# Attention on one Trainium2 core: value products and sums issued in fuller runs

## Chip, cores and metric

One core of a Trainium2 chip runs the whole program. The metric is the device time of one execution in microseconds. The time before is the median of three runs, 3506.79 us (3504.61 to 3517.21).

## What is computed

A transformer block in fp32 on x of shape (4, 2048, 512): layer norm, then causal attention with 16 heads of 32 channels, and beside it a gated feed-forward part, both added to x. The part that the change touches is the attention of the reference:

```python
scores = jnp.einsum('bhqd,bhkd->bhqk', q, k)
scores = jnp.where(causal, scores, -jnp.inf)
attn = jax.nn.softmax(scores / np.sqrt(HEAD_DIM), axis=-1)
ctx = jnp.einsum('bhqk,bhkd->bhqd', attn, v)
```

## The kernel before

Three stages follow each other: `project_and_ffn` (projections and the feed-forward part), `attention`, and `project_out`. Only `attention` is changed.

`attention` works on 16 groups (4 batch entries by 4 groups of 4 heads). A group has four units j = 0 to 3, each a block of 512 queries for the 4 heads. Unit j runs over its 4 (j + 1) key tiles of 128 keys, one tile per *step*, so a group has 4 + 8 + 12 + 16 = 40 steps and the stage has 640. The last four steps of a unit are diagonal: their key tile sees only 512, 384, 256 or 128 of the queries.

In a step TensorE does for each of the 4 heads a *score* product (`scores`, L887, plus on the diagonal a masking product, L893) into one of 3 banks `scores_t`. ScalarE takes the exponential of it into one of 7 buffers `probs` (L770). After each score comes one *check* product (`entry`, L873) of a later unit into one of another 3 banks. VectorE reduces a check to row maxima (full blocks at L820, cut diagonal blocks at L825), because softmax subtracts the maximum. A few entries transpose the finished maxima (L865, L812). The planner lists `PLACES` tell after which head each entry is issued, one per head.

After head 1 of step x TensorE issues a *run*: the value product `weigh` of step x - 1 (L911, into `o_ps`), and in some steps a sum `total` (L921, into `s_ps`). Each is a *quad*: four matmuls side by side, each into 32 of the 128 output partitions (`side_by_side`, L901; a quad leaves eight records in the trace). A sum runs over a *segment*: two steps, or on the diagonal two and the last four, whose exponentials GpSimd has added up in the buffer of the first (L749). GpSimd waits before the first of these adds until the value product has read that buffer (L745). The sum is issued `SUM_AT` = 3 steps after its segment's last step.

When a unit has ended, ScalarE copies `o_ps` to SBUF (L790) and later `s_ps` (L796). The first value product of the next unit waits for that copy (L910), and the first sum waits likewise (L918). VectorE inverts the sums in four pieces, 5, 7, 8 and 9 steps after the unit's end (L848), GpSimd multiplies (L760), and SP stores. All engines follow one order by step number x, written out in Python; each engine's queue is served in order. `until` (L591 to L597) plans which of the 7 buffers a step takes and which step's release ScalarE waits for.

Of the kernel before, what the change touches and what calls it, by code (L numbers as in the profile page):

```python
# [12 lines left out]
P = 128  # L13
# [4 lines left out]
BLK = 512  # L18
NB = T // BLK
ET = D // P  # L20
TT = BLK // P
# [488 lines left out]
def attention(nc, q_hi, q_lo, k_hi, k_lo, v_all, ctx_t):  # L510
# [5 lines left out]
    NX_STEP = NG * NSTEP  # L516
# [20 lines left out]
    for g in range(NG):  # L537
        for j in range(NB):
            tiles = unit_tiles(j)
# [9 lines left out]
    for _, row in rows_due:  # L549
        add_entry(row)  # L550
# [17 lines left out]
    def step(x):  # L568
        g, n = divmod(x, NSTEP)
        j = max(j for j in range(NB) if S0[j] <= n)  # L570
        return g, j, n - S0[j], n

    def unit_ended(x):
        if not 0 <= x < NX_STEP:
            return None
        g, j, kt, n = step(x)
        return g * NB + j if kt == STEPS[j] - 1 else None
# [6 lines left out]
    SEG = [[(g * NSTEP + S0[j] + kt) for kt in seg] for g in range(NG) for j in range(NB) for seg in segments(j)]  # L584
    SEG_OF = {x: s for s, seg in enumerate(SEG) for x in seg}
    ADD_OF = {}
    for x in range(NX_STEP):
        if x != SEG[SEG_OF[x]][0]:
            ADD_OF[x] = len(ADD_OF)
    SUM_AT = 3  # L590
    BUF, HELD_BY, until = [], [], [(0, None)] * NPR  # L591
    for x in range(NX_STEP):
        slot = min(range(NPR), key=lambda s: until[s][0])
        seg = SEG[SEG_OF[x]]
        BUF.append(slot)
        HELD_BY.append(until[slot][1])
        until[slot] = (seg[-1] + SUM_AT + 1 if x == seg[0] else x + 3, x)  # L597

    END = NX_STEP + NORM_AT + 2

    with ExitStack() as ctx:
# [3 lines left out]
        def sem(name):  # L605
            return ctx.enter_context(nc.semaphore(name))
# [35 lines left out]
        pv_done = sem("pv_done")  # L642
        tile_added = sem("tile_added")
        sm_done = sem("sum_done")
# [5 lines left out]
        with nc.Block() as block:  # L650
# [112 lines left out]
            @block.scalar  # L763
            def _(act):
                def exponentials(x, heads):
                    g, j, kt, n = step(x)
                    col = max(kt - j * TT, 0) * P
                    for h in heads:
                        act.wait_ge(qk_done, x * HG + h + 1)
                        nc.scalar.activation(pr[BUF[x]][:, h, col:], sT[(x * HG + h) % NS][:, col:],  # L770
                                             ACT.Exp, scale=SCALE).then_inc(ex_done, 1)

                for x in range(NX_STEP + 4):
                    if x < NX_STEP:
                        before = HELD_BY[x]
                        if before in ADD_OF:

                            act.wait_ge(tile_added, ADD_OF[before] + 1)
                            act.wait_ge(pv_done, before + 1)
                        elif before is not None:  # L780

                            act.wait_ge(sm_done, SEG_OF[before] + 1)
                        exponentials(x, (0, 1))

                    u = unit_ended(x - 1)
                    if u is not None:
                        if u >= 2:
                            act.wait_ge(on_done, u - 1)
                        act.wait_ge(pv_done, x)
                        nc.scalar.activation(o_sb[u % 2][:], o_ps[:], ACT.Copy).then_inc(o_cp, 1)  # L790
                    if x < NX_STEP:
                        exponentials(x, (2, 3))
                    u = unit_ended(x - 3)
                    if u is not None:
                        act.wait_ge(sm_done, SEG_OF[x - 3] + 1)
                        nc.scalar.activation(s_sb[u % 2][:], s_ps[:], ACT.Copy).then_inc(s_cp, 1)  # L796

            @block.vector
# [51 lines left out]
            @block.tensor  # L850
            def _(pe):
                pe.wait_ge(cst, 5)

                def entry(e):
                    dst = mx[e % NX]
                    if e >= NX:
                        if len(ENTRY[e - NX]) == 2:
                            og, oj = ENTRY[e - NX]
                            pe.wait_ge(row_done, og * NB + oj + 1)
                        else:  # L860
                            pe.wait_ge(mx_freed, TAKEN[e - NX])
                    g, j = ENTRY[e][:2]
                    if len(ENTRY[e]) == 2:
                        pe.wait_ge(neg_done, g * NB + j + 1)
                        nc.tensor.transpose(dst[0:HG * TT, 0:P], m_neg[j % 2][:], ident[:]).then_inc(mm_done, 1)  # L865
                        return
                    h, r, c = ENTRY[e][2:]
                    if e in BEGINS:
                        pe.wait_ge(kv_ld[g % 2][j], (g // 2 + 1) * 64)
                        b = g * NB + j  # L870
                        pe.wait_ge(q_ld[b % NQ], (b // NQ + 1) * 48)
                    w = BLK if c < j else max((r + 1) * P, 2 * P)
                    nc.tensor.matmul(dst[:, 0:w], qs[(g * NB + j) % NQ][0:QK_ROWS, h, r * P:(r + 1) * P],  # L873
                                     ks[g % 2][0:QK_ROWS, h, c * BLK:c * BLK + w], start=True, stop=True)\
                        .then_inc(mm_done, 1)

                def scores(x, h):
                    g, j, kt, n = step(x)
                    q = x * HG + h
                    dst = sT[q % NS]  # L880
                    if kt == 0 and h == 0:
                        pe.wait_ge(m_ld[j], (g + 1) * (HG * 16))
                    if q >= NS:

                        pe.wait_ge(ex_done, q - NS + 1)
                    col = min(max(kt - j * TT, 0) * P, BLK - 2 * P)
                    last = nc.tensor.matmul(dst[:, col:], ks[g % 2][0:QK_ROWS + 1, h, kt * P:(kt + 1) * P],  # L887
                                            qs[(g * NB + j) % NQ][0:QK_ROWS + 1, h, col:],
                                            start=True, stop=True)
                    if kt >= j * TT:  # L890

                        d = (kt - j * TT) * P
                        last = nc.tensor.matmul(dst[:, d:d + P], ident_b[:], tri_b[:], start=False, stop=True,  # L893
                                                skip_group_check=True)
                    last.then_inc(qk_done, 1)

                def side_by_side(dst, x, lhs, first, last):
                    g, j, kt, n = step(x)
                    col = max(kt - j * TT, 0) * P
                    for h in range(HG):  # L900
                        done = nc.tensor.matmul(dst[h * HD:(h + 1) * HD, col:], lhs[h], pr[BUF[x]][:, h, col:],  # L901
                                                start=first, stop=last)
                    return done

                def weigh(x):
                    g, j, kt, n = step(x)
                    pe.wait_ge(ex_done, (x + 1) * HG)
                    if kt == 0 and x > 0:

                        pe.wait_ge(o_cp, g * NB + j)  # L910
                    side_by_side(o_ps, x, [vs[g % 2][:, kt, h * HD:(h + 1) * HD] for h in range(HG)],  # L911
                                 kt == 0, kt == STEPS[j] - 1).then_inc(pv_done, 1)

                def total(s):
                    seg = SEG[s]
                    g, j, kt, n = step(seg[0])
                    if kt == 0 and s > 0:
                        pe.wait_ge(s_cp, g * NB + j)  # L918

                    pe.wait_ge(tile_added, ADD_OF[seg[-1]] + 1)  # L920
                    side_by_side(s_ps, seg[0], [ones[:]] * HG, kt == 0, unit_ended(seg[-1]) is not None)\  # L921
                        .then_inc(sm_done, 1)

                for e in range(N_BEFORE):
                    entry(e)
                pe.wait_ge(one_rows, 2)
                for x in range(NX_STEP + 4):
                    for h in range(HG):
                        if x < NX_STEP:
                            scores(x, h)  # L930
                            for e in PLACES[x * HG + h]:
                                entry(e)
                        if h == 1:
                            if 1 <= x < NX_STEP + 1:
                                weigh(x - 1)
                            s = SEG_OF.get(x - SUM_AT)
                            if s is not None and SEG[s][-1] == x - SUM_AT:
                                total(s)


# [177 lines left out]
```

## Time and profile before

| | before |
|---|---|
| median of the runs | 3506.79 us |
| the profiled execution | 3502.68 us, its span 3501.0 us |
| mean granted TensorE clock | 0.988 of full |
| busy, share of the span: TensorE, its weight loads | 97%, 60% |
| VectorE, ScalarE, GpSimd | 66%, 50%, 56% |

The span runs from the first to the last instruction of the core. Busy is the time covered by the records of an engine. Matmuls are pipelined and their records overlap: one that lasts 0.40 us can be followed by the next after 0.23 us. So the start of a matmul tells more than its length. In a line of the timeline a bracket gives the idle time of the engine before it and what ended that; in the other views the idle time stands behind the last bar.

### The profile page before, as it was taken

Reading aid. Unit: us, or ns where it says so; the run is one execution under the profiler, and the core shown is the slowest. Engines: PE = TensorE matmul, PEld = TensorE weight load, DVE = VectorE, ACT = ScalarE, POOL = GpSimd, SP = SyncE. Lnnn points to the kernel's source line nnn. Section 1 sums busy time; section 2 is a strip of 40 time slices with the busy share of each in tenths; the row PEclk is TensorE's granted clock in tenths of the full one; section 3 lists DMA queues with packets and bytes.
Section 4 is the critical chain, followed back from the end, with each engine's and each line's share of the span. In section 5 each row is a group of like instructions: output and inputs, shape, how many; then the busy total and the mean of one; then the engine's idle time right before and its main releaser. Section 6 shows DMA issues by size and latency. Waiting matters only on the chain. (4 is left out here: it accounts for less than half of the span.)

```text
span 3501.0 us, 51040 instructions
## 1 busy us (share of the span) xinstructions
PE 3396.4 (97%) x18640; PEld 2095.0 (60%) x18640; DVE 2300.8 (66%) x4925; ACT 1734.1 (50%) x3363; POOL 1951.9 (56%) x709
## 2 busy tenths in 40 slices
PE   7999999999999799999999999999999999999699
PEld 6887887887887344544554554554554554554287
DVE  6554555555455687787787787787787787786122
ACT  4333333333333156666666666666666666666421
POOL 1212121211122377787787777777787787787743
PEclk9999999999999699999999999999999999999899
DMA  5343234333423723313313313313313313300277
GB/s 159 109 136 94 85 118 130 91 90 117 128 88 94 145 54 73 80 43 73 82 40 73 82 40 73 82 40 73 83 40 73 83 40 73 82 19 10 81 264 253
DMA packets 219739, 314.50 MB, mean 90 GB/s; under 512 B 17632, under 2 KB 84192, under 8 KB 219488
## 3 DMA queue, kind: packets, MB, share of 16 engines
q1 hardware_dynamic: 211040, 294.46, 31.6%
q10 hardware_dynamic: 8448, 16.78, 1.3%
q8 instruction: 147, 2.41, 0.3%
q14 instruction: 104, 0.85, 0.1%
HBM read 176.43 MB, written 134.22 MB: 89 GB/s over the span
## 5 line engine op out<-in xcount | busy, mean ns | idle before, releaser
L749 POOL TENSOR_TENSOR probs<-probs 128x2048 f32<-128x2048 f32 (+3 forms) x432 | 1556.6, 3605 | 507.5 <-ACT probs L770 484.6
L770 ACT ACTIVATE probs<-scores_t 128x512 f32<-128x512 f32 (+3 forms) x2560 | 1229.3, 535 | 858.6 <-PE scores_t L887 449.2
L820 DVE TENSOR_REDUCE m_part<-scores 128x1 f32<-128x512 f32 x1536 | 953.5, 681 | 210.0 <-PE scores L873 206.0
L873 PE MATMUL scores<-k_stack,q_stack 96*128 96x512 f32 (+2 forms) x2560 | 1035.6, 409 | 34.8 <-DMA v_group<-v_all 18.6
L887 PE MATMUL scores_t<-q_stack,k_stack 97*128 97x512 f32 (+2 forms) x2560 | 1005.1, 398 | 10.8 <-ACT probs L770 6.0
L887 PEld LDWEIGHTS scores_t<-q_stack,k_stack 97*128 97x128 f32 x2560 | 484.8, 190 | 538.9 <-ACT probs L770 271.5
L825 DVE CUSTOM_DVE_ANT_0 junk<-scores,tri 128x128 f32<-128x128 f32 (+3 forms) x1024 | 466.1, 488 | 224.4 <-PE scores L873 208.5
L901 PE MATMUL o_ps<-probs,v_group 128*32 128x512 f32 (+3 forms) x5120 | 600.9, 541 | 0.4 <-ACT probs L770 0.4
L873 PEld LDWEIGHTS scores<-k_stack,q_stack 96*128 96x128 f32 x2560 | 502.0, 197 | 116.3 <-DVE m_part L820 42.4
L210 POOL TENSOR_TENSOR x_block<-x_block,bias 128x512 f32<-128x512 f32 x68 | 137.6, 2051 | 625.6 <-DVE xn L328 625.6
L464 PE MATMUL ring<-a_hi,w_hi 128*128 128x512 f32 x768 | 305.0, 397 | 7.1 <-DVE f_out L438 3.0
L464 PE MATMUL ring<-a_lo,w_hi 128*128 128x512 f32 x768 | 304.0, 396 | 0.0
L464 PE MATMUL ring<-a_hi,w_lo 128*128 128x512 f32 x768 | 303.9, 396 | 0.0
L848 DVE RECIPROCAL s_sb<-s_sb 128x128 f32<-128x128 f32 x256 | 238.2, 938 | 70.6 <-ACT s_sb L796 70.6
L264 ACT ACTIVATE st_hi<-ring 128x512 fp32r<-128x512 f32 x128 | 76.2, 599 | 347.2 <-PE ring L464 342.5
L221 POOL TENSOR_TENSOR f_out<-f_out,x_block 128x512 f32<-128x512 f32 x64 | 82.0, 1294 | 290.2 <-DVE f_out L438 289.9
L893 PE MATMUL scores_t<-tri_b,ident_b 128*128 128x128 bf16 x1024 | 237.6, 232 | 0.0
L901 PE MATMUL s_ps<-probs,ones 128*32 128x512 f32 x1664 | 217.5, 594 | 8.3 <-POOL probs L749 8.3
L464 PE MATMUL ring<-w_hi,b_hi 128*128 128x512 f32 x512 | 206.8, 404 | 2.1 <-DVE st_lo L355 2.1
L464 PE MATMUL ring<-w_hi,b_lo 128*128 128x512 f32 x512 | 202.4, 395 | 0.0
L464 PE MATMUL ring<-w_lo,b_hi 128*128 128x512 f32 x512 | 202.3, 395 | 0.0
L901 PEld LDWEIGHTS o_ps<-probs,v_group 128*32 128x32 f32 x5120 | 100.7, 108 | 164.4 <-issue 96.9
(86 smaller groups left out, 3290.4 us busy)
## 6 DMA issues: line engine op xcount, KB each, us to landing
q_stack<-q_hi SPq DMA_DIRECT2D x128, 256.0 KB, 4.5
k_stack<-k_hi SPq DMA_DIRECT2D x128, 256.0 KB, 6.2
x_block<-in_x SPq DMA_DIRECT2D x17, 1024.0 KB, 6.5
q_hi<-st_hi SPq DMA_DIRECT2D x64, 256.0 KB, 2.6
q_lo<-st_lo SPq DMA_DIRECT2D x64, 256.0 KB, 3.3
k_hi<-st_hi SPq DMA_DIRECT2D x64, 256.0 KB, 3.5
k_lo<-st_lo SPq DMA_DIRECT2D x64, 256.0 KB, 4.3
v_all<-v_st SPq DMA_DIRECT2D x64, 256.0 KB, 2.3
```

Source lines behind the costliest of these rows:

```text
L210: nc.gpsimd.tensor_tensor(buf[:, t, :], buf[:, t, :], bias[:], ALU.add).then_inc(res_done, 1)
L221: nc.gpsimd.tensor_tensor(f_out[c % 2][:], f_out[c % 2][:], xb[blk % 2][:, t, :], ALU.add).then_inc(part_done, 1)
L464: last = nc.tensor.matmul(out[:], lhs, rhs, start=(k == 0), stop=(k == len(pairs) - 1))
L749: nc.gpsimd.tensor_tensor(acc[:, :, col:], acc[:, :, col:], tile[:, :, col:], ALU.add)\
L770: nc.scalar.activation(pr[BUF[x]][:, h, col:], sT[(x * HG + h) % NS][:, col:], ACT.Exp, scale=SCALE).then_inc(ex_done, 1)
L820: nc.vector.tensor_reduce(dst, mx[s][:], AX_X, ALU.max).then_inc(mx_freed, 1)
L825: nc.vector.tensor_tensor_reduce(out=junk[s][:, 0:w], in0=mx[s][:, 0:w], in1=tri[:, BLK - w:BLK], scale=1.0, scalar=MASKED, op0=ALU.add, o ...
L848: nc.vector.reciprocal(sums, sums).then_inc(rc_done, 1)
L873: nc.tensor.matmul(dst[:, 0:w], qs[(g * NB + j) % NQ][0:QK_ROWS, h, r * P:(r + 1) * P], ks[g % 2][0:QK_ROWS, h, c * BLK:c * BLK + w], star ...
L887: last = nc.tensor.matmul(dst[:, col:], ks[g % 2][0:QK_ROWS + 1, h, kt * P:(kt + 1) * P], qs[(g * NB + j) % NQ][0:QK_ROWS + 1, h, col:], s ...
L893: last = nc.tensor.matmul(dst[:, d:d + P], ident_b[:], tri_b[:], start=False, stop=True, skip_group_check=True)
L901: done = nc.tensor.matmul(dst[h * HD:(h + 1) * HD, col:], lhs[h], pr[BUF[x]][:, h, col:], start=first, stop=last)
```

## The change

Runs are now planned ahead. At step x the planner collects the value products that are due (of steps before x) until their widths make 1024 columns, and then sums that are due (their segment ended 3 or more steps ago) while the width is below 1024. If what it has is narrower than 896 columns, nothing is issued in this step and all of it waits for a later one. `VALUES_AT` and `SUMS_AT` hold the result. TensorE and ScalarE follow these lists: ScalarE copies `o_ps` and `s_ps` in the step whose run ends the unit. The buffers' planning takes the new steps of the last reading. Place in the step (after head 1), products, waits, checks, and the orders of VectorE, GpSimd and SP are as before.

```diff
-    SUM_AT = 3
+    SUM_AT, RUN = 3, 2 * BLK
+    VALUES_AT, SUMS_AT, PV_STEP, SUM_STEP = {}, {}, {}, {}
+    pv, total_of = 0, 0
+    for x in range(NX_STEP + SUM_AT + 3):
+        tiles, sums, width = [], [], 0
+        while pv < min(x, NX_STEP) and width < RUN:
+            g, j, kt, n = step(pv)
+            tiles.append(pv)
+            width += BLK - max(kt - j * TT, 0) * P
+            pv += 1
+        while total_of < len(SEG) and SEG[total_of][-1] + SUM_AT <= x and width < RUN:
+            sums.append(total_of)
+            width += BLK
+            total_of += 1
+        if width < RUN - P and x < NX_STEP:
+            pv, total_of = pv - len(tiles), total_of - len(sums)
+            continue
+        VALUES_AT[x], SUMS_AT[x] = tiles, sums
+        for y in tiles:
+            PV_STEP[y] = x
+        for s in sums:
+            SUM_STEP[s] = x
...
-        until[slot] = (seg[-1] + SUM_AT + 1 if x == seg[0] else x + 3, x)
+        until[slot] = (SUM_STEP[SEG_OF[x]] + 1 if x == seg[0] else max(PV_STEP[x] + 1, x + 3), x)
...
-                    u = unit_ended(x - 1)
-                    if u is not None:
+                    for y in VALUES_AT.get(x, []):
+                        u = unit_ended(y)
+                        if u is None:
+                            continue
                         if u >= 2:
                             act.wait_ge(on_done, u - 1)
-                        act.wait_ge(pv_done, x)
+                        act.wait_ge(pv_done, y + 1)
                         nc.scalar.activation(o_sb[u % 2][:], o_ps[:], ACT.Copy).then_inc(o_cp, 1)
...
                         if h == 1:
-                            if 1 <= x < NX_STEP + 1:
-                                weigh(x - 1)
-                            s = SEG_OF.get(x - SUM_AT)
-                            if s is not None and SEG[s][-1] == x - SUM_AT:
+                            for y in VALUES_AT.get(x, []):
+                                weigh(y)
+                            for s in SUMS_AT.get(x, []):
                                 total(s)
```

## Rows read from the trace of the kernel before

**Rows 1.** Busy time by stretch (columns as headed), the attention stage.
```profile
core 0: us, PE busy (x) PEld busy (x) DVE busy (x) ACT busy (x) POOL busy (x), PEclk, DMA share, GB/s
...
1179.00:3290.00 2111.00, 2086.22 (x12943) 1047.03 (x12943) 1636.23 (x3890) 1283.34 (x2687) 1627.54 (x493) 1.00 0.26 61
```
**Rows 2.** Timeline (start us, length us, engine, line), TensorE, two full steps.
```profile
2425.30 0.50 PE L887 MATMUL scores_t<-q_stack,k_stack 97*128 97x512 f32 x1
2425.64 0.39 PE L873 MATMUL scores<-k_stack,q_stack 96*128 96x512 f32 x1
...
2427.36 1.06 PE L901 MATMUL o_ps<-probs,v_group 128*32 128x512 f32 x8
2428.24 1.04 PE L901 MATMUL s_ps<-probs,ones 128*32 128x512 f32 x8
2429.22 0.50 PE L887 MATMUL scores_t<-q_stack,k_stack 97*128 97x512 f32 x1
...
2431.29 1.07 PE L901 MATMUL o_ps<-probs,v_group 128*32 128x512 f32 x8
2432.28 0.50 PE L887 MATMUL scores_t<-q_stack,k_stack 97*128 97x512 f32 x1
```
**Rows 3.** Timeline, VectorE, the four checks of the first of these steps.
```profile
2426.07 2.49 DVE L820 TENSOR_REDUCE m_part<-scores 128x1 f32<-128x512 f32 x4 [0.47 <-PE scores L873]
```
**Rows 4.** Timeline, VectorE, steps 9 to 13 of a group, reciprocals included.
```profile
2283.52 0.56 DVE L825 CUSTOM_DVE_ANT_0 junk<-scores,tri 128x384 f32<-128x384 f32 x1 [1.24 <-PE scores L873]
...
2288.76 0.95 DVE L848 RECIPROCAL s_sb<-s_sb 128x128 f32<-128x128 f32 x1
2289.62 2.41 DVE L820 TENSOR_REDUCE m_part<-scores 128x1 f32<-128x512 f32 x4
2291.95 0.94 DVE L848 RECIPROCAL s_sb<-s_sb 128x128 f32<-128x128 f32 x1
2292.81 2.41 DVE L820 TENSOR_REDUCE m_part<-scores 128x1 f32<-128x512 f32 x4
```
**Rows 5.** Groups by form, cut checks of one group of heads, 2143 to 2274 us.
```profile
L825 DVE CUSTOM_DVE_ANT_0 junk<-scores,tri 128x384 f32<-128x384 f32 x16 | 8.1, 555 | 2.8 <-PE scores L873 2.7
...
L825 DVE CUSTOM_DVE_ANT_0 junk<-scores,tri 128x256 f32<-128x256 f32 x16 | 6.5, 424 | 5.4 <-PE scores L873 4.8 <-issue 0.3
...
L825 DVE CUSTOM_DVE_ANT_0 junk<-scores,tri 128x128 f32<-128x128 f32 x16 | 4.4, 287 | 3.3 <-PE scores L873 2.8
```
**Rows 6.** Timeline, TensorE, steps 12 and 13 of the same group.
```profile
2289.63 0.40 PE L887 MATMUL scores_t<-q_stack,k_stack 97*128 97x512 f32 x1
2290.30 0.49 PE L873 MATMUL scores<-k_stack,q_stack 96*128 96x512 f32 x1 [0.27 <-DVE m_part L820]
...
2292.36 0.40 PE L873 MATMUL scores<-k_stack,q_stack 96*128 96x512 f32 x1
2292.95 0.50 PE L887 MATMUL scores_t<-q_stack,k_stack 97*128 97x512 f32 x1 [0.19 <-ACT probs L770]
2293.49 0.50 PE L873 MATMUL scores<-k_stack,q_stack 96*128 96x512 f32 x1
2293.92 1.07 PE L901 MATMUL o_ps<-probs,v_group 128*32 128x512 f32 x8
```
**Rows 7.** Timeline, TensorE, the last value product of a unit.
```profile
2382.58 0.42 PE L901 MATMUL o_ps<-probs,v_group 128*32 128x128 f32 x8
```
**Rows 8.** Timeline, ScalarE, the copy after it.
```profile
2383.14 0.60 ACT L790 ACTIVATE o_sb<-o_ps 128x512 f32<-128x512 f32 x1
2383.63 2.09 ACT L770 ACTIVATE probs<-scores_t 128x512 f32<-128x512 f32 x4
```
**Rows 9.** Timeline, GpSimd, the longest chain of adds in a group.
```profile
2277.61 12.93 POOL L749 TENSOR_TENSOR probs<-probs 128x2048 f32<-128x2048 f32 x3 [2.40 <-ACT probs L770]
2290.50 1.28 POOL L760 TENSOR_TENSOR o_norm<-o_sb,s_sb 128x512 f32<-128x512 f32 x1
2291.74 3.79 POOL L749 TENSOR_TENSOR probs<-probs 128x1024 f32<-128x1024 f32 x2
```

More of the change, by code:

```diff
@@ L771, in exponentials @@
                                              ACT.Exp, scale=SCALE).then_inc(ex_done, 1)
-                for x in range(NX_STEP + 4):
+                for x in range(END):
                     if x < NX_STEP:
@@ L792, in _ @@
                         exponentials(x, (2, 3))
-                    u = unit_ended(x - 3)
-                    if u is not None:
-                        act.wait_ge(sm_done, SEG_OF[x - 3] + 1)
+                    for s in SUMS_AT.get(x, []):
+                        u = unit_ended(SEG[s][-1])
+                        if u is None:
+                            continue
+                        act.wait_ge(sm_done, s + 1)
                         nc.scalar.activation(s_sb[u % 2][:], s_ps[:], ACT.Copy).then_inc(s_cp, 1)
@@ L926, in _ @@
                 pe.wait_ge(one_rows, 2)
-                for x in range(NX_STEP + 4):
+                for x in range(END):
                     for h in range(HG):
@@ L933, in _ @@
                         if h == 1:
-                            if 1 <= x < NX_STEP + 1:
-                                weigh(x - 1)
-                            s = SEG_OF.get(x - SUM_AT)
-                            if s is not None and SEG[s][-1] == x - SUM_AT:
+                            for y in VALUES_AT.get(x, []):
+                                weigh(y)
+                            for s in SUMS_AT.get(x, []):
                                 total(s)
```

## The prediction

> **What bounds the kernel now.** I read first the busy time by stage. In the attention stage (1179 to 3290 us) TensorE is busy for 2086 of 2111 us at the full clock, VectorE for 1636, GpSimd for 1628 and ScalarE for 1283 [rows 1]. So TensorE sets the end there, and the change touches only its order of work and waits tied to it. The other two stages are not edited. Next I read TensorE's timeline over two steps of one width, to price a run [rows 2], then VectorE's timeline [rows 3, 4], because it sits next to TensorE in that stage with three PSUM banks between them, and TensorE's timeline at the same place [rows 6].
>
> One group (40 steps, 160 heads, four units) takes 130.4 us, sixteen of them follow each other, and the kernel's own order repeats with that period. I work out one group and multiply by 16. A step's number below is its place in the group (0 to 39).
>
> **What a run costs.** From the first score after a run to the first after the next it takes 3.06 us with one quad (2429.22 to 2432.28) and 3.92 us with two (2425.30 to 2429.22) [rows 2]. The second quad costs 0.86 to 0.87 (2427.36 to 2428.24, a little more with the way out). Eight other matmuls at 0.234 us make 1.87. So a run costs 3.06 - 1.87 - 0.87 = 0.32 us beyond its quads, part on the way in and part on the way out (the first score after it is followed after 0.34 instead of 0.23 us). I take 0.31.
>
> **What the change removes.** Following the new loop over one group: runs stand at steps 1, 2, 5, 6, 8, 9, 13, 14, 16, 17, 18, 20, 21, 25, 26, 28, 29, 30, 32, 33, 34, 36, 37. These are 23 in place of 40, and 369 in place of 641 in all. The quads stay the same: 640 values and 208 sums. Saved: 17 x 0.31 = 5.3 us per group, 84 us in all. The Trainium skill, page TensorEngine Tiling (Array Packing), section Key Properties, says that changing the tiling mode drains TensorE; by that rule alone the change is worth these 84 us, and it appears as the first rival below.
>
> **What it adds, first: VectorE no longer gets the pause.** Between runs TensorE issues one score and one check (the row-maximum product, L873) per head, 0.468 us. VectorE takes a full check every 0.60 us (four in 2.49 us, the last one 0.68 long) [rows 3], a cut one in about its duration less 0.08 [rows 5], and each of the 16 reciprocals of a group in 0.86 (2288.76 to 2289.62) [rows 4]. TensorE may be three checks ahead, by the three banks. Today a run of 0.5 to 2 us after every fourth head lets VectorE catch up. After the change there are stretches of 8, 12 and 16 heads without a run. The check of head k can start no earlier than 0.92 + (VectorE's work on checks 0 to k-3 and the reciprocals among them). The 0.92 is 0.34 from the first score to its check, 0.44 to VectorE's start (2425.64 to 2426.07 or 2426.08) [rows 2, 3], 0.08 for the last one's longer duration, and 0.05 for the release. Unhindered it would start at about 0.34 + 0.47 k; heads with masks and narrower products take 0.41 to 0.6.
>
> This sum can be tried on today's kernel. In steps 9 to 13 VectorE works without a pause from 2283.52 to 2295.2, three reciprocals included [rows 4], and TensorE waits 0.43 us ahead of the check at 2290.30, 0.35 ahead of the score at 2292.95 and 0.3 at 2293.49 [rows 6]. That is 1.1 us; the formula gives 10.85 against 9.6 us, 1.25. So the formula holds within 0.2 us, and no run placed inside such a stretch costs anything today.
>
> The stretches after the change, each with VectorE's earliest time for the last check, TensorE's own, and the wait in us:
> steps 2 to 5 (12 heads, one reciprocal): 7.35, 5.8, 1.55; 6 to 8 (8, one reciprocal): 4.4, 3.35, 1.05; 9 to 13 (16, three reciprocals): 10.85, 7.35, 3.5; 14 to 16 (8): 3.9, 3.6, 0.3; 18 to 20 (8, one): 4.25, 3.55, 0.7; 21 to 25 (16, none, narrow checks): 6.85, 6.8, 0.05; 26 to 28 (8): 0.3; 30 to 32 (8, one and the transposed maxima): 4.95, 3.75, 1.2; 34 to 36 (8): 0.15; 37 to 41 (16, none): 8.7, 8.0, 0.7.
> An example: 30 to 32 has two checks (1.2), four checks, a reciprocal and the maxima (3.45), two checks (1.2), less the last three (1.8), which is 4.05, and 0.92 makes 4.95. The thirteen stretches of four heads wait for nothing, since three checks fit in the banks. Sum 9.5 us, against 1.8 today (0.55 in step 5, 1.1 in 12 and 13, 0.15 elsewhere): 7.7 us more per group. In 9 to 13 the meaning is plain: three runs of 2.24 us in all lay where TensorE had to wait anyhow; their quads now come behind it, and their entry and exit bring nothing.
>
> **Second: a wait for ScalarE inside a run.** At steps 1, 5, 13 and 25 the run holds the last value products of a unit and the first of the next one. The latter wait (L910) until ScalarE has copied o_ps. Today a whole step lies between the two, and the copy (L790) costs TensorE nothing. In the row, the copy starts 0.56 us after the start of the last quad (2382.58 to 2383.14) and takes 0.60 [rows 7, 8]; the next quad would otherwise start 0.22 after it. So TensorE stands 0.56 + 0.60 - 0.22 = 0.94 us. ScalarE has by then finished the exponentials of heads 0 and 1 of the step, because TensorE waited for VectorE just before. Queued behind the waiting quad are the rest of the run and all scores, nothing else can fill in. 4 x 0.94 = 3.8 us per group. From below it costs nothing if the copy were ready, which this order excludes; from above 1.5 us each if ScalarE is an exponential late.
>
> **What costs nothing.** GpSimd's add of a segment's second tile waits (L745) for the value product of the first, which now comes up to a step later. Its longest chain, from the add at 2277.61, takes 17.9 us until the last narrow add ends at 2295.53 [rows 9]. After the change it starts once the first quad of step 8's run is done, and the sum that needs it stands in step 14, 21.3 us after (an estimate: the rest of three runs 5.7 us, six steps of scores and checks at about 1.87 us 11.2, waits 4.4). Spare: 3.4 us, but only while the waits for VectorE are there. ScalarE's exponentials follow each other every 0.49 us (four in 2.09, the last 0.60) [rows 8], so it keeps up with 0.47 within the three banks. The buffers (7) are planned so that each one's last reader is issued at least one step before it is refilled. SP's queue gets no new wait: the stores stay tied to the same steps.
>
> **The sum.** Per group -5.3 + 7.7 + 3.8 = +6.2 us, times 16 = +99 us. On the profiled execution (span 3501.0, time 3502.7) that is 3602; the median of the runs is 4 us higher, so I take 3604 us, 2.8% slower. For this case alone the range is 3570 to 3640: the stretches may be off by 2 us per group (the largest, 9 to 13, was 0.15 too high when tried on today's order), the copies by 0.3 us each.
>
> **Rivals.** (1) *The entry and exit decide and the waits are hidden.* If VectorE had more slack than the formula says, only the copy remains: 3507 - 84 + 61 = 3484 us; with both hidden 3423. Against it: the wait rows in steps 12 and 13 of today's kernel, which appear with runs still between. This is the other side, faster. The same skill page, section PSUM Bottleneck, speaks for the forecast: tiling speeds up TensorE but not the emptying of PSUM. (2) *Half cover.* VectorE recovers more than I count, because in narrow steps TensorE's pitch is itself up to 0.6 us: half the new waits vanish, -5.3 + 3.9 + 3.5 = +2.1 per group, +34, 3541 us. (3) *GpSimd becomes the late one.* Its adds start up to a step later behind L745; if the chain is 3 us longer than counted, the sums in steps 2, 14 and 26 wait for it (L920), 1 to 2 us each, +4 per group, +64 on the forecast: 3668 us. For it: GpSimd is busy for 77% [rows 1]; against it: the 3.4 us to spare. It decides from a chain over 21.3 us. (4) *The change does not do what it says.* The run list above comes out of the code, so this has almost no chance. A fifth outcome is a balance near zero, with the waits at 5.3.
>
> **Chances.** Forecast (3570 to 3640) 0.60; half cover (3524 to 3570) 0.15; GpSimd or more waits (above 3640) 0.11; near zero 0.05; faster 0.09 (copy alone 0.06, both hidden 0.03). A measurement of this kernel can tell about 0.5% from no change. Slower 0.86, same 0.05, faster 0.09. The range 3535 to 3655 leaves out rival 1, the balance near zero and the upper half of rival 3.
>
> **What would show it.** Right: TensorE's idle time in the stage grows from 25 to over 120 us (its records overlap and hide some 0.15 us of each wait), with most of it ended by VectorE's checks (L820, L825) and some 60 us by ScalarE's copy (L790), 64 times about 0.9 us; the period of a group is 136 to 137 us; the step from a run of two to the next with four heads stays 3.9 us. Wrong: if the idle time ended by VectorE stays under 30 us, the banks hold more than I count; if the adds (L749) end waits of s_ps, it is rival 3; if the copy ends no wait, my reading of L910 is wrong.

## The result: 3.7% slower

The changed kernel takes 3640.47 us (median of 4 runs, 3638.17 to 3644.53) against 3507.92 us for the kernel before in the same session. The ratio is 1.037, 95% interval 1.0347 to 1.0392. The forecast was 3604 us in a range of 3535 to 3655. The direction and the range held; the loss is 133 us where I had summed 99. The narrower range given for the forecast's own case, 3570 to 3640 us, was missed by half a microsecond: the result falls into the outcome "GpSimd or more waits (above 3640)", which had a chance of 0.11.

The page of the profiled execution (span 3642.8 us), parts 1 and 5, the groups that answer to those of before:

```profile
span 3642.8 us, 51040 instructions
...
PE 3442.3 (94%) x18640; PEld 2138.1 (59%) x18640; DVE 2283.7 (63%) x4925; ACT 1740.2 (48%) x3363; POOL 1950.0 (54%) x709
...
L771 POOL TENSOR_TENSOR probs<-probs 128x2048 f32<-128x2048 f32 (+3 forms) x432 | 1554.7, 3600 | 648.2 <-PE o_ps L927 331.9
...
L899 PE MATMUL scores<-k_stack,q_stack 96*128 96x512 f32 (+2 forms) x2560 | 1077.0, 426 | 73.7 <-DVE m_part L846 33.2
...
L927 PE MATMUL o_ps<-probs,v_group 128*32 128x512 f32 (+3 forms) x5120 | 574.5, 552 | 54.9 <-ACT o_sb L814 54.9
```

The instructions are the same in number. What is new stands behind the last bars: TensorE idles 54.9 us in front of value products, all of it for ScalarE's copy of `o_ps`, and 73.7 us in front of checks (34.8 before; some 19 us of either are one wait for a DMA).

Busy time by stretch, the attention stage (columns as in [rows 1]) and two pieces of it of equal length:

```profile
1179.00:3425.00 2246.00, 2125.99 (x12906) 1086.44 (x12906) 1618.74 (x3890) 1286.73 (x2678) 1620.70 (x492) 0.97 0.25 58
...
1942.00:1958.00 16.00, 13.78 (x69) 7.40 (x72) 11.42 (x24) 7.52 (x16) 11.06 (x6) 0.79 0.27 67
2215.00:2231.00 16.00, 12.85 (x87) 6.54 (x90) 12.42 (x31) 8.06 (x19) 14.81 (x6) 1.00 0.17 48
```

Against [rows 1] TensorE's idle time in the stage went from 25 to 120 us, and the granted clock from 1.00 to 0.97. The waits by pair, whole run (us in total, times, longest):

```profile
PEld scores L899 <- DVE m_part L846: 116.0, 271, 1.1
PE o_ps L927 <- ACT o_sb L814: 54.9, 63, 1.1
PE scores L899 <- DVE m_part L846: 33.2, 58, 0.7
```

In the kernel before the first of these pairs was 42.4 us in 83 waits, the third 11.4 in 36, and the second didn't exist. And the place worked out in the prediction, steps 9 to 13 of a group, TensorE's timeline:

```profile
2216.83 0.44 PE L913 MATMUL scores_t<-q_stack,k_stack 97*128 97x384 f32 x1
...
2221.19 0.50 PE L899 MATMUL scores<-k_stack,q_stack 96*128 96x512 f32 x1 [0.66 <-DVE m_part L851]
2221.53 0.28 PE L913 MATMUL scores_t<-q_stack,k_stack 97*128 97x256 f32 x1
...
2224.44 0.50 PE L899 MATMUL scores<-k_stack,q_stack 96*128 96x512 f32 x1 [0.69 <-DVE m_part L846]
...
2227.63 0.49 PE L899 MATMUL scores<-k_stack,q_stack 96*128 96x512 f32 x1 [0.67 <-DVE m_part L846]
2228.05 1.50 PE L927 MATMUL o_ps<-probs,v_group 128*32 128x384 f32 x24
2230.70 1.07 PE L927 MATMUL o_ps<-probs,v_group 128*32 128x512 f32 x8 [1.14 <-ACT o_sb L814]
2231.70 0.50 PE L913 MATMUL scores_t<-q_stack,k_stack 97*128 97x512 f32 x1
```

From the first score to the last check it is 2227.63 - 2216.83 = 10.80 us; the prediction's formula gave 10.85. VectorE works through that stretch without a pause, as it did before [rows 4]:

```profile
2222.89 0.95 DVE L874 RECIPROCAL s_sb<-s_sb 128x128 f32<-128x128 f32 x1
2223.75 2.42 DVE L846 TENSOR_REDUCE m_part<-scores 128x1 f32<-128x512 f32 x4
2226.08 0.94 DVE L874 RECIPROCAL s_sb<-s_sb 128x128 f32<-128x128 f32 x1
2226.94 2.42 DVE L846 TENSOR_REDUCE m_part<-scores 128x1 f32<-128x512 f32 x4
2232.47 0.69 DVE L846 TENSOR_REDUCE m_part<-scores 128x1 f32<-128x512 f32 x1 [3.11 <-PE scores L899]
```

Then it idles 3.11 us, while TensorE does the four quads that used to lie inside its work. The copy inside the run, ScalarE's timeline:

```profile
2229.96 0.60 ACT L814 ACTIVATE o_sb<-o_ps 128x512 f32<-128x512 f32 x1 [2.37 <-PE o_ps L927]
```

The run starts at 2228.05 and its first three quads (768 columns, 0.87 us per 512) are done being issued at about 2229.36; the fourth starts at 2230.70. TensorE stands 1.34 us. This is the longest of these waits: the bracket has 1.14 us, and the mean of the 63 is 54.9 / 63 = 0.87. The usual case, from the same step two groups later, TensorE's timeline:

```profile
2508.91 1.50 PE L927 MATMUL o_ps<-probs,v_group 128*32 128x384 f32 x24
2511.28 1.07 PE L927 MATMUL o_ps<-probs,v_group 128*32 128x512 f32 x8 [0.87 <-ACT o_sb L814]
2512.28 0.50 PE L913 MATMUL scores_t<-q_stack,k_stack 97*128 97x512 f32 x1
```

Here the fourth quad comes 2.37 us after the first where the widths alone give 1.31, so TensorE stands 1.06 us.

A group (first score of a group to the first of the next) takes 137.1 to 137.5 us where the clock stays full, for example 2181.18 to 2318.66, and 138.6 to 140.4 in nine of the ten groups in which it falls (the tenth, in which it fell for 3.4 us, took 137.4); before it was 130.4.

### The profile page after: what moved, and what is told of

Its sections match the earlier page's. It is cut to its first block and busy times, and to the rows that moved or that the text cites. A ratio compares the mean times of both kernels' runs of the same rounds, so it can differ in the third digit from the quotient of the medians.

```text
span 3642.8 us, 51040 instructions
## 1 busy us (share of the span) xinstructions
PE 3442.3 (94%) x18640; PEld 2138.1 (59%) x18640; DVE 2283.7 (63%) x4925; ACT 1740.2 (48%) x3363; POOL 1950.0 (54%) x709
## 5 line engine op out<-in xcount | busy, mean ns | idle before, releaser
L771 POOL TENSOR_TENSOR probs<-probs 128x2048 f32<-128x2048 f32 (+3 forms) x432 | 1554.7, 3600 | 648.2 <-PE o_ps L927 331.9
L846 DVE TENSOR_REDUCE m_part<-scores 128x1 f32<-128x512 f32 x1536 | 949.6, 679 | 358.3 <-PE scores L899 354.7
L899 PE MATMUL scores<-k_stack,q_stack 96*128 96x512 f32 (+2 forms) x2560 | 1077.0, 426 | 73.7 <-DVE m_part L846 33.2
L913 PEld LDWEIGHTS scores_t<-q_stack,k_stack 97*128 97x128 f32 x2560 | 494.1, 193 | 409.1 <-issue 320.5
L927 PE MATMUL o_ps<-probs,v_group 128*32 128x512 f32 (+3 forms) x5120 | 574.5, 552 | 54.9 <-ACT o_sb L814 54.9
L851 DVE CUSTOM_DVE_ANT_0 junk<-scores,tri 128x128 f32<-128x128 f32 (+3 forms) x1024 | 457.9, 485 | 225.5 <-PE scores L899 213.3
L210 POOL TENSOR_TENSOR x_block<-x_block,bias 128x512 f32<-128x512 f32 x68 | 137.5, 2050 | 626.5 <-DVE xn L328 626.5
L927 PEld LDWEIGHTS o_ps<-probs,v_group 128*32 128x32 f32 x5120 | 126.6, 111 | 259.7 <-issue 179.0
```

Source lines behind the costliest of these rows:

```text
L210: nc.gpsimd.tensor_tensor(buf[:, t, :], buf[:, t, :], bias[:], ALU.add).then_inc(res_done, 1)
L771: nc.gpsimd.tensor_tensor(acc[:, :, col:], acc[:, :, col:], tile[:, :, col:], ALU.add)\
L846: nc.vector.tensor_reduce(dst, mx[s][:], AX_X, ALU.max).then_inc(mx_freed, 1)
L851: nc.vector.tensor_tensor_reduce(out=junk[s][:, 0:w], in0=mx[s][:, 0:w], in1=tri[:, BLK - w:BLK], scale=1.0, scalar=MASKED, op0=ALU.add, o ...
```

## The experiments

All times are medians; the ratio is to the kernel before on the same chip, which took 3505.7 to 3507.9 us each time. "A group" is the typical time of one group in the profiled execution. e4, e6, e7 and e9 leave out part of the maxima, e9 part of the exponentials too, so they do not compute the reference; they are there to tell who sets the pace.

| label | time, us | ratio, 95% interval | a group, us |
|---|---|---|---|
| e1_no_mix | 3510.0 | 1.0007 (0.9998 to 1.0017) | 130.5 |
| e2_recip_in_runs | 3549.1 | 1.0123 (1.0108 to 1.0138) | 132.7 |
| e3_no_mix_recip | 3502.1 | 0.9987 (0.9977 to 0.9996) | 130.0 |
| e4_light_after | 3541.7 | 1.0102 (1.0085 to 1.0119) | 132.7 |
| e5_first_later | 3561.4 | 1.0153 (1.0139 to 1.0167) | 133.3 |
| e6_light_before | 3475.7 | 0.9914 (0.9898 to 0.9931) | 129.2 |
| e7_light_after_banks | 3734.7 | 1.0652 (1.0634 to 1.0671) | 144.5 |
| e8_before_recip | 3489.0 | 0.9947 (0.9934 to 0.9960) | 129.5 |
| e9_light_checks_exp | 3518.6 | 1.0035 (1.0021 to 1.0049) | 131.4 |
| e10_three_skips | 3480.4 | 0.9927 (0.9913 to 0.9941) | 128.5 |
| e11_before_recip_norm | 3487.4 | 0.9944 (0.9932 to 0.9956) | 129.2 |

### The wait for the copy: e5_first_later

```diff
             SUM_STEP[s] = x
+    for x in sorted(VALUES_AT):
+        y = VALUES_AT[x][-1] if len(VALUES_AT[x]) > 1 else None
+        if y is not None and step(y)[2] == 0 and x + 1 in VALUES_AT:
+            VALUES_AT[x].pop()
+            VALUES_AT[x + 1].insert(0, y)
+            PV_STEP[y] = x + 1
```

> The changed kernel with one thing moved: a unit's first value product leaves the run that ends the unit before (steps 1, 5, 13, 25) and goes to the head of the next run (2, 6, 14, 26), a step later. The same 23 runs per group in the same places, the same stretches; only the wait inside a run for the copy of o_ps is gone. If that wait costs what the changed kernel's trace shows per step over my forecast (about 1.25 us, 64 times), this gives 3640 - 80 = 3560 us. If the stand was also cover in which VectorE caught up, some of it comes back as waits for checks: up to 3590 us. If the copy cost nothing of its own (it would only stand in for waits for VectorE): 3640 us.

Measured 3561.4 us, 79 us less than the changed kernel, with the same runs and stretches. TensorE's timeline in the same place:

```profile
2190.73 0.50 PE L905 MATMUL scores<-k_stack,q_stack 96*128 96x512 f32 x1 [0.66 <-DVE m_part L852]
2191.16 1.50 PE L933 MATMUL o_ps<-probs,v_group 128*32 128x384 f32 x24
2192.59 0.50 PE L919 MATMUL scores_t<-q_stack,k_stack 97*128 97x512 f32 x1
```

The run leaves after 1.43 us, and the quad that moved costs 0.87 in the next; together 2.30 where the changed kernel usually takes 2512.28 - 2508.91 = 3.37. So the stand was worth 1.07 us. The wait for VectorE ahead of the run is still there (0.66). A group at the full clock goes from 137.1 to 133.3 us: 3.8 us, 61 in all, the size of the forecast term. Four stands come to 4.2 or 4.3 us; most of the rest comes back in step 26. It takes 5.14 us, 0.35 more than the 3.92 of the changed kernel and the 0.87 of the quad that moved there, because a value product that comes a step later also starts GpSimd's adds later, and TensorE's weight load for the sum waits for them (1300 to 3200 us):

```profile
PEld s_ps L933 <- POOL probs L777: 14.4, 14, 1.1
```

The rest of the 79 us goes with the low clock, which this kernel shows in two of its middle groups (135.0 and 135.3 us in place of 133.3), while in the changed one it lengthens nine.

### VectorE's share: e2_recip_in_runs, e4_light_after, e6_light_before

e2 places each reciprocal in a step that has a run:

```diff
-    INVERT_AT = (5, 7, 8, 9)
+    INVERT_AT = ((5, 5, 6, 6), (5, 6, 7, 9), (5, 6, 7, 9), (6, 6, 6, 7))
...
-                            for piece in range(TT):
+                            for j, piece in [(j, piece) for j in range(NB) for piece in range(TT)]:
...
-                                u = unit_ended(x - INVERT_AT[piece])
-                                if u is not None:
+                                u = unit_ended(x - INVERT_AT[j][piece])
+                                if u is not None and u % NB == j:
```

> The changed kernel with the 16 reciprocals per group moved on VectorE to steps that have a run (ends + 5, 5, 6, 6 for j = 0; + 5, 6, 7, 9 for j = 1 and 2; + 6, 6, 6, 7 for j = 3), so none lies in a stretch without runs. Nothing else changes. My theory: the waits in the stretches 2 to 5, 6 to 8, 9 to 13, 18 to 20 and 30 to 32 shrink by 0.86 us per reciprocal taken out, about 5.5 us per group (88 us), and the low clock after the longest wait goes as well (26 us): about 3526 us. Rival A (copy) and rival B (GpSimd): within 20 us of 3640.

Measured 3549.1 us, 91 us faster than the changed kernel. So work of VectorE alone, moved by up to three steps and not reduced, takes two thirds of the loss away. That refutes both rivals as the main cause. It is 23 us short of the expected 3526: a group fell by 4.4 us and not 5.5. Its groups 2 to 15 take 132.6 to 133.0 us; none of groups 2 to 16 has a stretch at the low clock.

e4 and e6 make the full checks cheap on VectorE, in the changed kernel and in the one before. They reduce only half of the columns; cut checks and reciprocals stay as they are:

```diff
-                        nc.vector.tensor_reduce(dst, mx[s][:], AX_X, ALU.max).then_inc(mx_freed, 1)
+                        nc.vector.tensor_reduce(dst, mx[s][:, 0:BLK // 2], AX_X, ALU.max).then_inc(mx_freed, 1)
```

> The changed kernel, but the full checks reduce only 256 of their 512 columns on VectorE (the other half of the maxima is left out), so a check takes about 0.35 us in place of 0.60. TensorE's work is the same. My theory: the waits for VectorE fall from 9.5 to about 2 us per group (reciprocals remain), the clock stays full, the copy waits remain: about 3487 us. Rivals A and B: above 3620 us.

> The kernel before with full checks reduced over only 256 of 512 columns (half of the maxima left out), the partner of e4_light_after. My theory: only the 1.8 us per group of waits for VectorE in steps 5, 12 and 13 can go: about 3480 us. Then with light checks the change would cost 3542 - 3480 = 62 us although VectorE hardly counts, which needs a cause beside it: the copies (80 us) and ScalarE in the stretches (about 2 us per group, 35 us) less 84. Rival: VectorE's checks cost the kernel before nothing: 3507 us, and the change costs 35 us with light checks.

e4 gives 3541.7 (expected 3487), e6 gives 3475.7 (expected 3480). With dear checks the change costs 133 us, with cheap ones 66. So half of the loss is VectorE's full checks (and the low clock behind them). The other half isn't free of VectorE: step 11 of e4 takes 3.05 us against 2.24 in e2, where its reciprocal is moved away, and TensorE still waits for cut checks (L851). What else is in it are the copies (61), and a third cost that I had put at nothing. Rows of e4, waits from 1300 to 3200 us:

```profile
PE o_ps L927 <- ACT o_sb L814: 48.9, 56, 1.1
PEld scores_t L913 <- ACT probs L792: 41.2, 155, 0.5
PEld scores L899 <- DVE m_part L851: 38.9, 125, 0.9
```

### ScalarE's share: e7_light_after_banks, e9_light_checks_exp

In e4 the steps 7, 15, 19, 23, 27 and 39, which have no run, take 0.26 to 0.46 us more from first score to first score than their scores and checks take in the kernel before, where no wait stands. e7 is e4 with a bank moved from the checks to the scores:

```diff
-    NX = 3
-    NS = 3
+    NX = 2
+    NS = 4
```

> e4_light_after (changed kernel, light checks) with one PSUM bank moved from the checks (3 to 2) to the scores (3 to 4), so that TensorE can be four scores ahead of ScalarE. If the 0.3 us that every step without a run shows in e4 is ScalarE's pace (0.49 us per exponential and a copy among them, against 0.47 us per head), it goes: about 2 us per group, 3542 - 32 = 3510 us. If it comes from something else it stays, and the lost bank of the checks can only add: 3542 us or more.

It gave 3734.7 us and tells nothing on ScalarE: two banks are too few for the checks even when they are cheap. In its waits (same stretch as above) those for VectorE have grown, and scores no longer wait for ScalarE's exponentials:

```profile
PEld scores L899 <- DVE m_part L846: 150.1, 628, 0.8
PEld scores L899 <- DVE m_part L851: 98.9, 294, 0.9
```

Its one lesson is the price of a check bank, even against one more for the scores: 193 us against e4, a slower clock included (0.965 of full in the mean against 0.984). e9 asks the same question by cheaper exponentials in the full steps, on top of e4 and with the banks as they were:

```diff
                     col = max(kt - j * TT, 0) * P
+                    end = BLK // 2 if kt < j * TT else BLK
...
-                        nc.scalar.activation(pr[BUF[x]][:, h, col:], sT[(x * HG + h) % NS][:, col:],
+                        nc.scalar.activation(pr[BUF[x]][:, h, col:end], sT[(x * HG + h) % NS][:, col:end],
```

> e4_light_after (changed kernel, full checks over 256 of 512 columns) with the exponentials of the full steps also over 256 of 512 columns; the other half of these buffers is set to zero once at the start of the stage (some 20 us more there). Left out are half of the maxima and half of those exponentials; TensorE's work is the same. If the 0.3 us that each step without a run shows in e4 beyond its own work is ScalarE's pace, it goes: a group takes 130.6 us in place of 132.7, about 3542 - 34 + 20 = 3528 us. If it is VectorE, or lies within TensorE, a group stays at 132.7 us and the time at 3560.

A group takes 131.4 us, 1.3 less than in e4 of the 2.1 expected (3518.6 us in all). Step 27 shows it, TensorE's timeline of e4 and then of e9:

```profile
2226.37 0.39 PE L899 MATMUL scores<-k_stack,q_stack 96*128 96x512 f32 x1
2226.81 0.50 PE L913 MATMUL scores_t<-q_stack,k_stack 97*128 97x512 f32 x1
2227.15 0.40 PE L899 MATMUL scores<-k_stack,q_stack 96*128 96x512 f32 x1
```

```profile
2211.32 0.40 PE L903 MATMUL scores<-k_stack,q_stack 96*128 96x512 f32 x1
2211.55 0.40 PE L917 MATMUL scores_t<-q_stack,k_stack 97*128 97x512 f32 x1
2211.79 0.40 PE L903 MATMUL scores<-k_stack,q_stack 96*128 96x512 f32 x1
```

In e4 the score comes 0.44 us after the check and the next check 0.34 after that; in e9 both are 0.23 to 0.24. So in steps 7, 15 and 27 the extra is ScalarE's pace: step 15 lasts 2.19 us in e4 and 1.88 in e9 (medians of groups 2 to 15). It lasts 2.18 in the changed kernel, so this cost stands there too. In steps 19, 23 and 39, where checks are cut (not made cheaper here), the 0.26 to 0.31 us stayed. In 19 the exponentials were made cheaper, so there it isn't ScalarE; in 23 and 39, which are diagonal, they were not, and e9 does not decide.

### Short stretches: e1_no_mix, e3_no_mix_recip

```diff
-        tiles, sums, width = [], [], 0
-        while pv < min(x, NX_STEP) and width < RUN:
+        tiles, sums, width, ended = [], [], 0, False
+        while pv < min(x, NX_STEP) and width < RUN and not ended:
...
+            ended = kt == STEPS[j] - 1
             pv += 1
...
-        if width < RUN - P and x < NX_STEP:
+        if width < RUN - P and not ended and x < NX_STEP:
```

> A run never holds value products of two units: it ends with a unit's last one and is then issued at any width. 26 runs per group in place of 23 (before: 40), no stretch longer than 8 heads. My theory (the change loses to waits for VectorE's checks and to the wait for the copy of o_ps inside a run): the copy wait is gone (61 us), the low-clock stretches too (26 us or more), three more runs cost 0.9 us per group, the waits for VectorE stay about as large (8.5 us per group): about 3545 us. Rival A (the copy wait is all that matters beside the runs): 3640 - 61 + 15 = 3594 us. Rival B (GpSimd's adds, held back by later value products, set the pace): no less than 3620 us.

> Both: no run over two units, and the reciprocals in steps with a run (+ 5, 5, 7, 7 for j = 0; + 5, 8, 9, 9 for j = 1 and 2; + 7, 7, 8, 8 for j = 3). My theory: 14 runs fewer than before give 4.3 us per group, waits for VectorE about 2 us where the kernel before has 1.8: 3441 us, faster than the kernel before by 1.9%. Rival A: 3594 us. Rival B: above 3600 us.

e1 takes 3510.0 us, the same as the kernel before, and 35 less than expected; e3 takes 3502.1, and 61 more than expected. For e1 I had added up one wait per stretch from a VectorE that starts late after a short run, which was too much. For e3 I had left 2 us of waits per group, and 5.7 us are there. 1.2 of them stand in step 13. Waits of 1300 to 3200 us in e3:

```profile
ACT o_sb L815 <- POOL o_norm L783: 26.3, 14, 1.9
PEld scores_t L914 <- ACT probs L793: 76.1, 163, 1.4
PE scores_t L914 <- ACT probs L793: 12.8, 14, 0.9
```

ScalarE's copy of `o_ps` waits there for GpSimd's multiply (a wait at L788 of the kernel before), 1.9 us each time, and the scores behind it wait for ScalarE. The other 4.5 us are 0.2 to 0.55 us in nearly every stretch of 8 heads. e3 has 14 runs fewer per group than the kernel before, worth 4.3 us, and gets 0.4. That is the change's idea with the two costs of its forecast, the copy inside a run and the reciprocals in the stretches, taken out. It is worth 0.1%: a stretch of 8 heads costs about what the run saved.

### A faster kernel: e8_before_recip, e10_three_skips, e11_before_recip_norm

e8 is the kernel before with other places for the reciprocals, by the same lines as in e2:

```diff
+    INVERT_AT = ((5, 6, 6, 7), (5, 7, 8, 9), (5, 7, 8, 9), (7, 8, 9, 9))
```

> The kernel before the change with the reciprocals alone moved: ends + 5, 6, 6, 7 for j = 0; + 5, 7, 8, 9 for j = 1 and 2; + 7, 8, 9, 9 for j = 3, which are steps with two quads or narrow checks. My theory: the waits for VectorE in steps 5, 12 and 13 go (1.65 us per group): 3507 - 26 = 3481 us, which would beat both kernels. If those waits come from the number of checks alone: 3507 us.

3489.0 us, 0.5% faster, two thirds of what was expected. The wait in step 5 and the one in step 12 are gone; 0.7 us in step 13 stay. e11 tries GpSimd's multiply as their cause; it moves the multiply of the longest unit one step earlier, and five of the reciprocals with it:

```diff
+    INVERT_AT = ((5, 5, 6, 6), (5, 7, 8, 9), (5, 7, 8, 9), (7, 7, 8, 8))
...
-                    u = unit_ended(x - NORM_AT)
-                    if u is not None:
+                    for at in (NORM_AT - 1, NORM_AT):
+                        u = unit_ended(x - at)
+                        if u is None or (u % NB == NB - 1) != (at < NORM_AT):
+                            continue
```

> The kernel before with the reciprocals and GpSimd's multiply placed as in e10, but all 40 runs: the partner of e10. If the 0.7 us that stayed in step 13 of e8 comes from the copy of o_ps waiting for that multiply, it goes: 3489 - 11 = 3478 us. If it is VectorE's work, it stays at 3489.

The 0.7 us in step 13 do go, and so do ScalarE's waits for the multiply (12.5 us in e8, none here), but the kernel takes 3487.4 us and not 3478: with two reciprocals in each of the steps 6 to 9, 0.6 us of waits for VectorE appear in step 8. So the cause was right and the gain was given back elsewhere.

> A version meant to be faster than both: one run in every step as before the change, except in local steps 10, 22 and 38 (narrow checks and narrow exponentials around them), whose value product goes to the next step's run; reciprocals at ends + 5, 5, 6, 6 for j = 0, + 5, 7, 8, 9 for j = 1 and 2, + 7, 7, 8, 8 for j = 3; GpSimd's multiply for j = 3 one step earlier, before that step's long add. My theory: e8 (3489) less 3 x 0.31 us per group for the skipped runs (15 us) and less the 0.7 us wait in step 13 (11 us): 3463 us. If skipping a run never pays, because ScalarE or VectorE take it back, the same as e11.

```diff
+        if x % NSTEP in (10, 22, 38) and x < NX_STEP:
+            continue
+        VALUES_AT[x], SUMS_AT[x] = list(range(pv, min(x, NX_STEP))), []
```

3480.4 us, ratio 0.9927 (0.9913 to 0.9941), the fastest of all with the reference's full work. It is 7 us below e11 (the slowest of its five runs lies 1.4 us below e11's fastest), and a group takes 128.5 against 129.2 us: three runs fewer give 0.75 of the 0.93 us that they cost. The 3463 us expected were not reached: the 0.6 us in step 8, some 10 us in all, stand here as in e11, and the skipped runs gave some 3 us less. The attention stage of e10, columns as in [rows 1]:

```profile
1179.00:3260.00 2081.00, 2062.82 (x12943) 1053.31 (x12943) 1630.53 (x3890) 1282.96 (x2687) 1628.22 (x493) 1.00 0.28 62
```

## Why the forecast came out as it did

**The price of a run, right.** 0.31 us for entry and exit. e10 gets back 0.25 of it per skipped run.

**The waits for VectorE, right in mechanism, and in most stretches in size.** The formula gave 10.85 us for steps 9 to 13 and the trace shows 10.80. Read the same way, from the first score to the last check at the full clock, the stretch 2 to 5 takes 7.30 us (formula 7.35), 6 to 8 takes 4.33 (4.4), 18 to 20 takes 4.10 (4.25) and 30 to 32 takes 4.90 (4.95). e2 shows it as a cause: the same work placed elsewhere takes 91 us away. Two stretches came out otherwise: 21 to 25 takes 7.30 us where the formula has 6.85, and 37 to 41 takes 8.39 where it has 8.7. And in 14 to 16 and in 26 to 28 the number came out by luck (3.98 us in both, 3.9 by the formula for the first): e4's cheap checks leave the wait there, and e9's cheap exponentials take it away, so ScalarE alone would have made it.

**The trial on the kernel before came out partly by luck.** Of its 1.1 us, 0.65 stand in step 13, and the line of the score at 2292.95 names ScalarE [rows 6]. ScalarE's timeline of the kernel before, same place:

```profile
2291.81 0.60 ACT L790 ACTIVATE o_sb<-o_ps 128x512 f32<-128x512 f32 x1 [1.08 <-POOL o_norm L760]
```

The copy of `o_ps` waits 1.08 us for GpSimd's multiply, which is queued behind the chain of adds [rows 9], and the exponentials wait behind the copy. Step 13 lasts 3.82 us; it stays at 3.81 with cheap checks (e6) and at 3.89 with the reciprocals moved away (e8), and falls to 3.08 when the multiply comes earlier (e11). So VectorE and ScalarE were both late there, each by about as much, and the step "the copy (L790) costs TensorE nothing" was wrong once in each group.

**The wait for the copy, right in place, a little too small.** I had 0.94 us per run; TensorE usually stands 1.06. In 55 of the 60 such runs from group 2 on, the copy starts 0.53 us after the start of the last quad and takes 0.60, as I had it, but the next quad starts only 0.14 after the copy's end, and that I had left out. In the other five, all in step 13, the copy starts 0.58 to 0.81 after the quad; the one at 2229.96 is the latest, and why is open. The net gain of e5, 3.8 us per group, equals the forecast's 4 x 0.94, because part of the gross 4.2 comes back.

**ScalarE, wrong.** "So it keeps up with 0.47 within the three banks" failed. Its copies lie in the same queue as the exponentials, and 8 heads at 0.49 against 0.47 us leave little of the three banks (this reason is argued; that ScalarE is the one is shown by e9). e9 against e4 puts 1.3 us per group on it, 21 us in all, in the changed kernel with cheap checks. With dear checks part of it coincides with VectorE's waits.

**The clock, not in the forecast.** In nine of the groups 2 to 15 a part ran at half the clock and the group took 138.6 us or more. These 14 groups average 138.7 us against 137.1 to 137.5 in the five others, about 20 us in all.

**The sum.** By its own terms the forecast is 3502.7 + 99 + 4 = 3606 us; it says 3604. In rival 2 the copies stand with 3.5 us where the sum has 3.8. Neither slip matters. A group at the full clock is 137.1 to 137.5, forecast 136.6. The 14 groups in the middle took 115.9 us more than before where 14 x 6.2 = 86.8 were expected (29 more). The first took 9.3 more (167.9 against 158.6) and the last 10.5 (134.6 against 124.1), 7 above the two times 6.2. Some 6 us lie in front of and behind the stage (its first score comes 2.5 us later, and 216.0 instead of 212.5 us follow its last), where no line was edited. That makes the 42 us between the forecast's 99 and the span's 142.

**The rivals.** The entry and exit did not decide. Half cover did not happen. GpSimd idles 331.9 us for value products, as the change makes it, but hardly anyone waits for it: between 1300 and 3400 us TensorE's weight loads for sums wait 4.9 us for its adds in nine waits. So the add chain had room in this kernel; in e5, one value product a step later used it up in step 26.

**The signs to look for.** Idle time of TensorE in the stage: forecast over 120 us, found 120. Most of it was to be ended by VectorE's checks; in the list of waits TensorE's matmuls have 33.2 and 10.7 us for them (L846, L851), less than the 54.9 for the copy; the other 20 us or so are in other or shorter gaps. Their sum of 44 us is over the 30 us that I had given as a sign of being wrong. The copy: forecast some 60 us in 64 waits, found 54.9 in 63. The group: forecast 136 to 137, found 137.1 to 140.4.

## What to carry to other kernels

Before filling an engine's order more tightly, ask who used the gaps: a run of long products that "interrupts" two slower engines can be what keeps them level with TensorE, and by the formula three banks between them cover about five heads in a row of full checks (stretches of 4, 8, 12 and 16 heads were run; those of 8 already waited). Count an engine's work between two pauses, with its rare long instructions, against the time of the engine ahead plus the buffers; that sum was good to 0.15 us in five of the ten long stretches here, and it also told where moving six reciprocals per group by one or two steps is worth 0.5%. When it agrees with a row, read who ended the wait in that row: a second engine can be late by the same amount, and then taking away the first gains nothing. When work of two units meets in one run, look for the wait that a step's distance used to hide.

## What the runs showed that I had not expected

**A wait costs more than itself.** After a wait of 0.2 us or more the following score or check starts 0.34 us later and not 0.235 (2221.19 to 2221.53), the same 0.1 us as after a run. So a wait of 0.2 to 0.3 us costs a third to a half more than its length.

**Half the clock without a long stop.** The timeline of a group in which the clock fell, with the same waits as the clean one shown above:

```profile
1943.56 0.50 PE L899 MATMUL scores<-k_stack,q_stack 96*128 96x512 f32 x1 [0.66 <-DVE m_part L851]
...
1946.80 0.80 PE L899 MATMUL scores<-k_stack,q_stack 96*128 96x512 f32 x1 [0.69 <-DVE m_part L846]
1947.39 0.63 PE L913 MATMUL scores_t<-q_stack,k_stack 97*128 97x512 f32 x1
1947.82 0.63 PE L899 MATMUL scores<-k_stack,q_stack 96*128 96x512 f32 x1
...
1950.94 2.73 PE L927 MATMUL o_ps<-probs,v_group 128*32 128x384 f32 x24
```

From 1947.39 on the matmuls follow each other after 0.43 us instead of 0.234, that is at 1.2 GHz instead of 2.4 (granted clock 0.79 in the mean of 1942 to 1958 us), with no idle time over 0.7 us in the lines ahead of it. In the clean group the same order of waits (0.66, 0.69, 0.67) kept the full clock (1.00 from 2215 to 2231 us). The Trainium skill, page TensorE: Matmul & The Clock Gate, section A second HAM failure mode: psum-queue depth-cycling, tells of a kernel that goes through its PSUM banks in turn and in which TensorE's short idle times between groups of matmuls make the clock go back and forth between its two levels. The trace agrees in kind: in groups 2 to 15 the changed kernel's clock fell only in steps 5 and 12, where waits of about 0.7 us stand, that of e4, e5 and e9 only in step 12, and that of e2, which takes 91 us less, in no step. Why one group falls and the next doesn't stays open.
